# Moving the low halves of expert 4, the beta sums and some tile turns between engines in a decoder layer with routed experts

## The diff under test

- `POOL_SPLITS` goes from 4 to 5: ScalarE scales expert 4's raw weights in place, one instruction more for each of its two parts, and GpSimd forms both low halves after its last scatter. ScalarE's `split_high(1, 4)` moves behind the last attended inverse deviation. VectorE loses these two splits, and its six others move one step forward (steps 3 to 8). The map's three parts move forward: counting and `expert_of_tile` in step 1, `tile_map` in step 2.
- On GpSimd `low_rows(6)` takes the place of a pause between the two scatters of pair 5; the beta sums of pairs 5 to 7 are made behind the splits, before the first output is sent.
- Tiles 5, 6 and 7 are turned by ScalarE (`XT = 5`).
- At the end TensorE adds x2 for each quarter just before its returned rows and does so for quarters 0 and 1 before it waits for the last pair. The orders of VectorE, ScalarE and the stores change: VectorE centres the last pair, takes up quarter 0, then goes on with the last pair; the last pair's final norm comes late.

```diff
-POOL_SPLITS = 4
+POOL_SPLITS = 5
+XT = 5
...
-            for n, w in enumerate((slice(XP, PAIRS), slice(0, 2), slice(2, 4), slice(4, 6), slice(6, XP))):
-                if 1 <= n < 4:
-                    sp_.wait_ge(f_out, n)
-                else:
-                    sp_.wait_ge(f_outv, 2 if n else 1)
+            for w, done, count in ((slice(0, 2), f_out, 1), (slice(2, 4), f_out, 2), (slice(XP, PAIRS), f_outv, 1),
+                                   (slice(6, XP), f_outv, 2), (slice(4, 6), f_out, 3)):
+                sp_.wait_ge(done, count)
...
             def returns(q):
                 w = slice(2 * q, min(2 * q + 2, XP))
+                added(SUM_AT[q], x2[:, w, :], start=True)
                 pe.wait_ge(g_ld[q], 16)
...
+            returns(0)
+            returns(1)
             pe.wait_ge(t_hl, len(SEQUENCE))
-            pe.wait_ge(t_acc, E)
             pe.wait_ge(m_x2b, PAIRS)
-            for q in range(4):
-                added(SUM_AT[q], x2[:, 2 * q:min(2 * q + 2, XP), :], start=True)
-            returns(0)
             with_beta(0)
-            returns(1)
-            with_beta(1)
             returns(2)
             with_x2(0)
+            pe.wait_ge(t_acc, E)
+            with_beta(1)
+            returns(3)
+            with_x2(1)
             with_beta(2)
-            returns(3)
             with_beta(3)
-            with_x2(1)
...
-            split_high(1, RAW - 1)
             turned_sum(PAIRS - 2)
...
             attended_inv_std(PAIRS - 1)
+            split_high(1, RAW - 1)
...
-                if HEAD <= n + 2 < HEAD + TILES and SEQUENCE[n + 2][1] >= E:
+                if HEAD <= n + 2 < HEAD + TILES and SEQUENCE[n + 2][1] >= XT:
                     turned_tile(SEQUENCE[n + 2][1])
...
             final_inv_std(0, False)
+            final_inv_std(1, False)
             final_inv_std(0, True)
-            final_inv_std(1, False)
             final_inv_std(2, False)
             final_inv_std(1, True)
             final_inv_std(3, False)
             final_norm(0)
+            final_inv_std(2, True)
             final_inv_std(4, False)
-            final_inv_std(2, True)
...
-                if HEAD - 2 <= n < HEAD + E - 2:
+                if HEAD - 2 <= n < HEAD + XT - 2:
                     turned_tile(n + 2 - HEAD)
...
                 if n == 1:
-                    scanned = count_extras()
+                    summed_tiles = expert_of_tile(count_extras())
                 if n == 2:
-                    summed_tiles = expert_of_tile(scanned)
-                if n == 3:
                     tile_map(summed_tiles)
-                if 2 <= n < 4:
-                    split_low(n - 2, RAW - 1)
-                if 4 <= n < 10:
-                    split_low(n % 2, RAW + (n - 4) // 2)
+                if 3 <= n < 9:
+                    split_low((n - 3) % 2, RAW + (n - 3) // 2)
...
-            last_pair()
+            centred_last = last_centred()
             returned(0)
-            vector_final(0)
+            centred(0)
+            last_summed(centred_last)
             returned(1)
+            centred(1)
             summed(0)
             returned(2)
+            centred(2)
             final_bias(0)
             summed(1)
             returned(3)
+            centred(3)
+            summed(2)
             final_bias(1)
-            summed(2)
+            vector_final(0)
             summed(3)
             final_bias(2)
             vector_final(4)
...
             scatter(5, 0)
-            pause(2)
+            low_rows(6)
             scatter(5, 1)
-            low_rows(6)
             second_weights(4)
             scatter(6, 0)
             scatter(6, 1)
+            split_low(0, 4)
+            split_low(1, 4)
+            for i in range(PAIRS - 3, PAIRS):
+                plus_beta(i)
...
-                if 2 <= t < 5:
-                    plus_beta(PAIRS - 5 + t)
```

More of the change, by code:

```diff
@@ L756, in turn_tile @@
                 if t >= 2:
-                    pe.wait_ge(t_xv, min(t - 1, E))
-                if t - 2 >= E:
-                    pe.wait_ge(t_xa, t - 1 - E)
+                    pe.wait_ge(t_xv, min(t - 1, XT))
+                if t - 2 >= XT:
+                    pe.wait_ge(t_xa, t - 1 - XT)
                 for w in range(2):
@@ L772, in hidden @@
                 else:
-                    pe.wait_ge(t_xv, min(k + 1, E))
-                    if k >= E:
-                        pe.wait_ge(t_xa, k + 1 - E)
+                    pe.wait_ge(t_xv, min(k + 1, XT))
+                    if k >= XT:
+                        pe.wait_ge(t_xa, k + 1 - XT)
                     x = xT[:, k % 3]
@@ L1763, in normed_at, with last_centred, last_summed @@
                 return bank[0:PT, NORM_AT[j // 2], (j % 2) * D:(j % 2 + 1) * D]
-            def last_pair():
+            def last_centred():
                 j = XP
                 dve.wait_ge(t_acc, E)
-                dve.wait_ge(m_x2b, PAIRS)
                 moments(0, lambda j: acc[:, j, :], f_var)
                 dve.wait_ge(f_var, 1)
-                a = own.mark(V.scalar_tensor_tensor(acc[:, j, :], acc[:, j, :], mv[:, j, 0:1], par("gamma", PT),
-                                                    ALU.subtract, ALU.mult))
-                own.need(a)
+                return own.mark(V.scalar_tensor_tensor(acc[:, j, :], acc[:, j, :], mv[:, j, 0:1], par("gamma", PT),
+                                                       ALU.subtract, ALU.mult))
+            def last_summed(centred_):
+                j = XP
                 dve.wait_ge(f_rstd, 1)
+                dve.wait_ge(m_x2b, PAIRS)
+                own.need(centred_)
                 a = own.mark(V.scalar_tensor_tensor(acc[:, j, :], acc[:, j, :], rstd[:, j:j + 1], x2b[:, j, :],
@@ L1784, in returned, with centred @@
                 moments(q + 1, returned_at, f_var)
+            def centred(q):
                 dve.wait_ge(f_var, q + 2)
```

## What the kernel has to compute

```
x = layernorm(x + mixer(x))          # convolution, phases, cumulative sums, gate, projection
x = layernorm(x + attend(x, ctx))    # each sequence attends to 1500 context rows of 96 features
x = layernorm(x + ffn(x))            # ffn(x) = layernorm(x + experts(x)) * gamma + beta
experts: logits = x @ Wr.T + br; the best 2 of 8 experts, weights by softmax over the two
         out = sum of weight * (relu(x @ W1[e].T + b1[e]) @ W2[e].T + b2[e]),  hidden width 512
```

## Baseline

| | |
|---|---|
| median of 3 executions | 195.3 us (194.76 to 197.42) |
| the profiled execution | 194.64 us |
| its span from first to last instruction | 192.8 us |
| mean granted TensorE clock | 0.986 of full speed |
| busy: TensorE, VectorE, ScalarE, GpSimd | 175.0, 148.7, 117.2, 64.4 us |

### Profiler output for the unedited kernel

One profiled execution on the slowest core, in us unless ns is written; L12 is line 12 of the kernel. 1 busy time (PEld: TensorE's weight loads), 2 busy tenths in 40 slices (PEclk: granted clock), 3 DMA queues, 4 the chain that ended last, 5 costly groups with the idle time before them and its releaser, 6 DMA issues.

```text
span 192.8 us, 4890 instructions
## 1 busy us (share of the span) xinstructions
PE 175.0 (91%) x1767; PEld 127.2 (66%) x1767; DVE 148.7 (77%) x383; ACT 117.2 (61%) x257; POOL 64.4 (33%) x83
## 2 busy tenths in 40 slices
PE   7999999978899899999999999797897999998950
PEld 6655454563453395674855797596897999998730
DVE  2669999989989988765767777567987889746782
ACT  2189979922646536687687874354564777642364
POOL 5000000000023400049588687630167555550130
PEclk9999999999999999999999999999999999999995
DMA  5999999994799439999767910114033201004102
GB/s 139 335 237 306 241 315 236 390 405 162 192 341 372 123 94 330 300 260 341 196 223 240 338 46 24 36 29 100 16 87 87 73 28 29 27 0 137 47 24 60
DMA packets 13355, 33.58 MB, mean 174 GB/s; under 512 B 2151, under 2 KB 5547, under 8 KB 13331
## 3 DMA queue, kind: packets, MB, share of 16 engines
q1 hardware_dynamic: 12212, 31.65, 54.6%
q0 software_dynamic: 1120, 1.62, 2.9%
HBM read 27.87 MB, written 5.80 MB: 175 GB/s over the span
## 4 chain that ended last, share of the span: by engine, by line
PE 68%; DVE 15%; issue 5%; ACT 4%; POOL 3%; DMA 2%; POOLq 0%; DVEq 0%; ACTq 0%
PE bank L496 9%; PE bank L801 8%; PE bank L551 8%; PE bank L784 7%; PE bank L576 7%; PE bank L506 5%; PE bank L563 4%; PE bank L515 3%; PE bank L824 3%; PE bank L484 3%; PE bank L782 3%; DVE ph L1549 3%; POOL slots L1861 2%; DVE home L1309 2%; DVE neg_max L1440 1%
## 5 line engine op out<-in xcount | busy, mean ns | idle before, releaser
L1948 POOL DMA_INDIRECT ret<-ctx_slot,ctxT_slot x21 | 20.2, 962 | 23.5 <-ACT ctx_slot L1155 13.5
L1142 ACT ACTIVATE ctx_slot<-bank 128x448 f16<-128x448 f32 x29 | 15.7, 543 | 17.0 <-PE bank L784 17.0
L1681 DVE SCALAR_TENSOR_TENSOR ctx_slot<-bank,ctx_slot 128x448 f16<-128x448 f32 x29 | 18.0, 622 | 9.2 <-ACT ctx_slot L1142 8.6
L551 PE MATMUL bank<-ctxT_slot,w_conv 97*64 97x500 f32 x96 | 21.8, 590 | 0.1
L1865 POOL TENSOR_TENSOR home<-home 128x896 f32<-128x896 f32 x1 | 2.1, 2081 | 53.4 <-ACT home L924 53.4
L496 PE MATMUL bank<-xpad,w_conv 128*128 128x448 f32 x48 | 18.2, 537 | 0.0
L1440 DVE TENSOR_REDUCE neg_max<-bank 120x1 f32<-120x1500 f32 x8 | 13.7, 1716 | 3.8 <-PE bank L551 3.8
L1309 DVE TENSOR_TENSOR_SCAN home<-reset,home 128x896 f32<-128x896 f32 x8 | 15.8, 2008 | 0.0
L1861 POOL DMA_INDIRECT slots<-mix,slot_i x14 | 13.4, 958 | 6.0 <-issue 3.8
L782 PE MATMUL bank<-half_sb,b_hl 128*128 128x112 f16 x64 | 12.8, 213 | 2.8 <-DVE home L1697 2.5
L576 PE MATMUL bank<-ctx_slot,ph 125*64 125x96 f32 x336 | 15.4, 248 | 0.0
(11 more groups left out here) (227 smaller groups left out, 433.2 us busy)
## 6 DMA issues: line engine op xcount, KB each, us to landing
ctx_slot<-ctx SPq DMA_DIRECT2D x16, 576.0 KB, 6.0
ctxT_slot<-ctx_T SPq DMA_DIRECT2D x16, 562.5 KB, 8.3
w_raw<-w SPq DMA_DIRECT2D x16, 256.0 KB, 7.0
slots<-w_raw SPq DMA_DIRECT2D x4, 796.2 KB, 24.9
ctxT_slot<-slots SPq DMA_DIRECT2D x21, 56.9 KB, 1.8
convw_sb<-conv_w SPq DMA_DIRECT2D x3, 256.0 KB, 5.6
ctxT_slot<-ret SPq DMA_DIRECT2D x3, 224.0 KB, 3.3
small_sb<-small SPq DMA_DIRECT2D x1, 522.5 KB, 8.2
```

The source lines that it names most:

```text
L551: mm = pe.matmul(bank[j * GAP:j * GAP + rows, n, 0:SN], qk_all[:, at:at + rows], ctxT_slot[:, s, j, n * SN:(n + 1) * SN], start=True, stop ...
L1681: V.scalar_tensor_tensor(hl[:, n % 3, :, 0:cols], bank[:, n % 3, 0:FC * TS].rearrange("p (f t) -> p f t", f=FC) [:, :, 0:cols], 0.0, hh[:, ...
L1948: G.indirect_dma_start(ret[:], bass.IndirectOffsetOnAxis(ap=xs_u[:, t, D + 1:D + 2], axis=0), out_st[:, t % OB, :], None, bounds_check=2 * ...
```

## A guess before measuring

TensorE's waits were taken as the bound in the expert phase, VectorE's work and waits at the end. 0.3 + 2.96 - 0.1 + 1.45 - 0.3 = 4.3 us off 194.64, plus 0.66, gave 191.0 us; range 189.6 to 192.9.

## On the chip

New time over old: 0.985, so faster.

| | before | with the change |
|---|---|---|
| median | 195.03 us (194.69 to 197.42, 4 runs) | 191.87 us (191.71 to 192.34, 4 runs) |
| the profiled execution | 194.64 us, span 192.8 | 192.34 us, span 190.5 |

The ratio is 0.985, with a 95% interval from 0.982 to 0.988: faster by 1.5%, clear of noise and a little under 2%. Forecast was 191.0 us in a range from 189.6 to 192.9. On another chip the same kernel gave 0.988 (0.984 to 0.993).

A forecast was written before the change was run, and what follows sets the result against it.

The forecast's parts named there:

- the first rival: Before the first tiles: VectorE queues behind GpSimd's long subtractions, costing 1.1 us instead of 0.3; 191.8 us, chance 0.20.
- The scatters: GpSimd before the first tile: the pause is left out and low_rows(6) only moves, saving 0.3 us.
- Expert 4 on ScalarE: Extra split instructions on ScalarE fit into its idle time before two copies and cost nothing.
- the second cover: 1.37 us of idle ScalarE before the copy of the last turned x2, to absorb 1.2 us of split instructions.
- The third stall: TensorE before tile 9: the last expert's low half comes a step earlier, so 1.46 us go.
- The first two stalls: TensorE before tiles 3 and 4: map and splits move, so 0.99 + 0.51 us go, all but 0.1.
- The cost beside GpSimd: VectorE's small routing instructions slowed by GpSimd's splits and sums behind the scatters: 0.3 us, between 0 and 1.4.
- The end: Behind the expert phase: fewer VectorE waits, last norm 1.1 us sooner, one store fewer; 1.45 us, bounds 0.5 to 2.3.
- the new wait for quarter 3's sum: VectorE near the end: one new wait of 0.5 us, with only the last pair's norm left to do.
- The store: Behind ScalarE's last norm: only one store issued, not two, saving 0.35 us.
- The slower rival: Last scatter held by work queued behind it on GpSimd, first tile 4.8 us later; 195.8 us, chance 0.05.

The follow-up runs named there:

- e6: Against e5: low_rows(6) placed behind the second scatter of pair 5, no pause ahead of it; 190.45 us, ratio 0.977.
- c_after: The changed kernel itself, unedited, measured again on a second chip as the measure for other runs; 192.78 us, ratio 0.988.
- e3: Against the changed kernel: expert 4's two low halves back on VectorE in steps 2 and 3, its other six splits in steps 4 to 9; 192.49 us.
- e7: Against the changed kernel: tiles 5 to 7 turned by VectorE again (XT = 8); 191.95 us, ratio 0.985.
- e5: Against the changed kernel: GpSimd's subtractions wait for the last pair's weights, beta sums come behind the last output scatter; 191.02 us, ratio 0.981.
- e1: Against the changed kernel: GpSimd's two subtractions wait for the last pair's weights, beta sums still directly behind them; 192.10 us, ratio 0.984.
- e4: Against the changed kernel: everything behind the expert phase (stores, sums, inverse deviations, moments) ordered as before the change; 193.46 us, ratio 0.993.
- e9: Against the changed kernel: the three beta sums placed ahead of GpSimd's two subtractions; 193.18 us, ratio 0.992.
- e2: Against the changed kernel: a GpSimd memset of 0.36 us between expert 4's two low halves; 192.65 us, ratio 0.986.
- e8: The same edit as e1, run again on another chip; 191.11 us, ratio 0.985.

## Review

### Why the prediction was right, and where it was not

The time fell within the range, the direction was right, and of the forecast gain of 4.3 us some 3.2 came (by medians). It landed on the first rival, 191.8 us, and not below 191.4, where the prediction had put the larger chance. That the median is only 0.9 us off has some luck in it: the sum was made on the profiled execution of the kernel before, and the two profiled executions differ by 2.3 us (2.7 without the 0.36 us ahead of the change), not by 4.3.

- **The scatters, 0.3 us: the step failed.** I had counted `low_rows(6)` as merely moved, since its GpSimd cost is the same in either place. But it moved beside VectorE's comparison for pair 6, which grew from 0.16 to 0.49 us (where it stood before: the earlier trace rows); the slots came later, and the scatter waited for these. The gain was 0.12 us, and e6 took 0.12 more by moving it back. The landing behind it was slower as well, 2.97 us to the first load where it had been 2.70, so that against the last exponential but one the first load came 0.15 us later in the changed kernel's profile; in c_after (2.57 us) it came 0.23 sooner. In neither did it count, since the turn of tile 0 stood behind the held comparison in both (5.61 and 5.62 us).
- **Expert 4 on ScalarE, nothing: right.** The last exponential came 0.53 us later (109.18 less the 0.36 us, against 108.29), the copy behind it at 110.85 - 0.36 = 110.49, exactly where it was the earlier trace rows; the second cover held to 0.1 us.
- **The third stall, 1.46 us: right**, to the hundredth. e3 brought 1.23 us of it back with the two halves; the other 0.2 us agree with the last split, which took 0.90 us beside a sum of beta and 0.68 in e3, where the sums are made sooner. The turns on ScalarE, which I had named as a part of this, had none in it (e7).
- **The first two stalls, 1.4 us: right. The cost beside GpSimd, 0.3 us: the term that was mis-sized.** From the last scatter to the turn of tile 9, 2.56 us had been forecast (2.86 less the 0.3) and 1.04 came. In e5 the subtractions start behind the comparison and the sums come last. From the turn of tile 0 to that of tile 9 it has 14.65 us where the kernel before has 17.53: 2.88 us less, where 2.86 were forecast for the stalls. Its tile 0 is turned 0.3 us later than before (4.84 against 4.54), which leaves 2.58 us of the tile phase. So the stalls were sized rightly, and the cost of GpSimd's instructions beside VectorE was 21.04 - 19.49 = 1.55 us, five times my 0.3 and over my upper bound of 1.4. The bound took each of VectorE's instructions to be held for one instruction of GpSimd; as it was worded (three times 1.16 us, half absorbed) it would have been 1.7, and with both of my bounds against me the forecast's own range would have ended at 193.05 and not 192.3. The row that I took for the estimate showed an instruction of VectorE that was first, with a sum arriving during it; what mattered was the other case, VectorE's arriving second.
- The first rival's mechanism was right: its named instruction, the comparison for the last pair's choice, was the one held. The Trainium skill, "SBUF — State Buffer", section "Who interferes with whom", says that of a VectorE instruction with two inputs in SBUF and a GpSimd instruction that reads SBUF the second waits for the first in full. The traces agree in kind (2.54 us with a reading GpSimd beside it, 0.17 without in e1), but 2.54 us is more than one such instruction of 1.16. The rival's price, 1.1 us for two waits, was too low as well: the comparison alone was held for 2.4 us beyond its own 0.17, of which 1.55 showed.
- **The end, 1.45 us: right in sum**, 1.5 by the profiles and 1.3 by e4, but its two parts were off in opposite ways, and that is luck. The last norm starts 1.44 us sooner where 1.1 was forecast, and 0.9 us of that are the waits, as forecast. The wait for TensorE's first sums fell from 0.6 to 0.2 us, the one for the last pair's inverse deviation is gone, the one for the bias fell from 0.6 to 0.2 us, and the new wait for quarter 3's sum was 0.3 us and not 0.5. The store, forecast at 0.35 us, gave nearly nothing: from the start of the last norm to the end of the span it takes 3.34 us before and 3.27 with the change (3.35 in c_after, 3.32 in e4). Two stores are still issued one behind the other there (from 187.8 and 188.2), where I had counted one.
- The slower rival, scatters held by what is queued behind them, is refuted by the changed kernel: its first load was issued 2.97 us behind the start of the last scatter (129.61), 1.35 us before GpSimd's run ended.

**What stays open.** When exactly VectorE is let in. The comparison passed the border between the two subtractions in three profiles (the changed kernel, c_after, e9); in e2, e4 and e7 it began beside the second one. In five of these six it ended 0.06 to 0.08 us after the last of the three sums had begun, wherever it had begun itself; in e9, where the subtractions are last, it was held to the end. The small instructions of e8 were let in at the next border each time, and so was the comparison in e3, beside sums alone (0.33 us). Whether the form of VectorE's instruction, that of GpSimd's or how far GpSimd has read ahead decides, these runs don't tell. Nor is it settled why the last scatter lands later when pair 6's low rows are made between the scatters of pair 5: from its start to the first load 2.6 to 3.2 us in ten profiles, nine of them above 2.9, against 2.3 to 2.7 in the three with the rows later. I have no experiment of its own on this. Nor is it shown what lowers TensorE's granted clock around the last scatter in four of the profiles.

### What to carry to other kernels

Work moved to an idle engine is not free if another engine's instructions are held while it runs: look for the short instructions that stand on the chain, here one with two operands in SBUF, and price each with the whole run of GpSimd instructions that may be ahead of it, not with one. A semaphore that lets the long ones start only behind the short ones costs nothing where GpSimd has time (here 1.55 us of tile phase came back for one wait and three sums in another place). And a stall ahead of a transfer that must be awaited anyway is worth only what it exceeds that transfer by.

### What the runs showed of the hardware that I had not expected

- A VectorE comparison of 112x16 float32 elements with both operands in SBUF took 0.16 or 0.17 us with GpSimd idle, and 1.7 to 2.5 us when it met a run of GpSimd subtractions of 1.16 us each with sums of 0.38 us behind or ahead of them; it did not get in between two subtractions (changed kernel, c_after, e9). With the sums behind, its end stood 4.00 us behind the start of the last scatter in four profiles, whether it began 1.46 or 2.30 us behind it.
- Instructions of VectorE on one row of 8 elements grew from 0.15 or 0.16 to 0.41 us beside a GpSimd subtraction and to 0.33 and 0.34 beside sums of 0.38 us (e8): small operands did not spare them the wait.
- The other direction was cheap: a split of 0.68 us that VectorE had begun took 0.90 us when a GpSimd sum arrived, and the one before it 0.79.
